# A graph layer's last windows: order of the half norm, the last sum, its write and the division

**Profiler page.** One profiled execution on the slowest core, in us unless ns is written; L12 is line 12 of the kernel. 1 busy time (PEld: TensorE's weight loads), 2 busy tenths in 40 slices (PEclk: granted clock), 3 DMA queues, 4 the chain that ended last, 5 costly groups with the idle time before them and its releaser, 6 DMA issues.

```text
span 4137.9 us, 86114 instructions
## 1 busy us (share of the span) xinstructions
PE 2627.3 (63%) x24555; PEld 2456.7 (59%) x24555; DVE 2503.6 (61%) x8830; ACT 1008.5 (24%) x2034; POOL 2985.3 (72%) x3139
## 2 busy tenths in 40 slices
PE   5566767676766666666745656566666666565655
PEld 3565666565656566666635556565656556565654
DVE  7366666666666666666644665666666566656655
ACT  4122222222222222222212222222222222222221
POOL 1777777777777777777737777777777777777773
PEclk8667675767676766676657676766666676767666
DMA  6333333333333333333333333333333333333331
GB/s 177 118 91 87 93 87 95 90 90 91 89 93 86 95 90 90 90 91 93 83 93 83 89 83 90 88 86 89 84 89 83 90 88 86 87 85 89 83 92 44
DMA packets 322162, 374.33 MB, mean 90 GB/s; under 512 B 188513, under 2 KB 220386, under 8 KB 321986
## 3 DMA queue, kind: packets, MB, share of 16 engines
q0 software_dynamic: 100032, 205.07, 18.3%
q1 hardware_dynamic: 150914, 145.68, 12.7%
q10 hardware_dynamic: 71168, 23.01, 2.2%
HBM read 332.18 MB, written 41.28 MB: 90 GB/s over the span
## 4 chain that ended last, share of the span: by engine, by line
POOL 72%; issue 23%; DVE 2%; PE 1%; POOLq 1%; ACT 0%; DMA 0%; DVEq 0%; ACTq 0%
POOL kv L462 72%; POOLq L460 0%; POOLq L458 0%; PE e_bank L615 0%; PE hid_bank L536 0%; DVE c_h L944 0%; PE q_bank L615 0%; DMA kv<-kv_table,src_slot 0%; DVE rstd L921 0%; DVE ssq L920 0%; PE acc_bank L596 0%; DVE ssq L918 0%; PE e_bank L541 0%; PE no_bank L523 0%; PE hid_bank L615 0%
## 5 line engine op out<-in xcount | busy, mean ns | idle before, releaser
L462 POOL DMA_INDIRECT kv<-kv_table,src_slot x3126 | 2981.4, 954 | 1100.2 <-issue 1009.6
L575 PE MATMUL e_bank<-we_sb,attr 128*128 128x128 f32 x3136 | 761.9, 420 | 1409.0 <-DVE prod L1129 1399.3
L575 PEld LDWEIGHTS e_bank<-we_sb,attr 128*128 128x128 f32 x3136 | 660.9, 311 | 1463.8 <-issue 1453.4
L1129 DVE TENSOR_TENSOR prod<-kv,e_bank 128x512 f32<-128x512 f32 x392 | 269.4, 687 | 1285.0 <-DMA kv<-kv_table,src_slot 1285.0
L596 PE MATMUL acc_bank<-msg,onehot_f 128*80 128x68 f32 x6272 | 824.9, 317 | 1.4 <-ACT onehot_f L753 1.4
L596 PEld LDWEIGHTS acc_bank<-msg,onehot_f 128*80 128x80 f32 x6272 | 798.7, 232 | 1.7 <-ACT onehot_f L753 1.7
L747 ACT ACTIVATE msg<-clip 128x32 f32<-128x32 f32 x392 | 89.9, 229 | 1752.8 <-DVE clip L1144 1752.8
L585 PEld LDWEIGHTS q_bank<-q_win,onehot_t 80*128 80x128 bf16 x9408 | 413.6, 113 | 55.6 <-issue 55.4
L585 PE MATMUL q_bank<-q_win,onehot_t 80*128 80x64 bf16 x9408 | 435.7, 213 | 0.0
L742 ACT COPY onehot_t<-t_bank 80x1024 bf16<-80x1024 bf16 x393 | 394.4, 1004 | 142.7 <-PE t_bank L568 103.0
L753 ACT CAST onehot_f<-onehot 128x640 f32<-128x640 bf16 x392 | 284.1, 725 | 426.4 <-issue 405.8
(11 more groups left out here) (131 smaller groups left out, 2344.8 us busy)
## 6 DMA issues: line engine op xcount, KB each, us to landing
attr<-in_edge_attr_t SPq DMA_DIRECT2D x392, 256.0 KB, 2.8
kv<-kv_table,src_slot POOLq DMA_INDIRECT x3126
q_win<-q_table SPq DMA_DIRECT2D x392, 30.0 KB
sums<-carry ACTq DMA_DIRECT2D x392, 21.2 KB
sums<-zeros SPq DMA_DIRECT2D x8, 850.0 KB, 6.8
nsum<-sums SPq DMA_DIRECT2D x94, 68.0 KB, 2.2
kv_table<-kvq ACTq DMA_DIRECT2D x47, 128.0 KB
q_table<-q_split ACTq DMA_DIRECT2D x47, 96.0 KB
```

The source lines that it names most:

```text
L462: nc.gpsimd.indirect_dma_start(out=kv[:, s, t, :], out_offset=None, in_=kv_table[l][:, :], in_offset=bass.IndirectOffsetOnAxis(ap=src_slot ...
L575: last = pe.matmul(e_bank[:, t::TILES // 2, :], attr[:, s, t * P:(t + 1) * P], we_sb[:, l, :], start=True, stop=True)
L1129: v.tensor_tensor(prod[:], kv[:, s, :, 0:D], e_bank[:], ALU.mult).then_inc(key_used, 1)
```

**Old kernel.**

| | before |
|---|---|
| median of 3 runs | 4133.85 us |
| profiled execution: time, span | 4139.78 us, 4137.9 us |
| busy: GpSimd, TensorE, VectorE, ScalarE | 72%, 63%, 61%, 24% |
| chain that ended last: GpSimd's gathers | 72% |
| the same chain, "issue" | 23% |
| mean granted TensorE clock, of full speed | 0.687 |
| `nsum<-sums` loads, 68 KB: median from issue to landing | 2.2 us |

**Task.**

```python
h = relu(layernorm(x))                       # once, before the layers
for l in range(2):
    Q, K, V = h @ wq, h @ wk, h @ wv         # per node
    Eh = edge_attr @ we                      # per edge
    s = sum(K[src] * Q[dst] * Eh, per head) / sqrt(16)
    score = exp(clip(s, -5, 5))
    wV, Z = segment_sum(V[src] * score, dst), segment_sum(score, dst)
    h1 = layer_norm(h + (wV / (Z + 1e-6)) @ wo + bo) * g1 + be1
    h  = layer_norm(h1 + relu(h1 @ w1 + b1) @ w2 + b2) * g2 + be2
return x + h
```

**Patch.** On VectorE, in the last pass with edges, the norm steps that were dealt out between the operations of group 3 are issued behind the whole group (the last 18 of the first norm's 22 steps fall there). In the first pass without edges, TensorE's `sum_group` of the last group stands at the head of the pass instead of behind `turn_h1` and `project_hidden`; ScalarE's `write_sums` stands at the head instead of behind `copy_h1_t` and `relu_hidden`; VectorE's `divide_sums` stands ahead of `second_norm` instead of behind it.

```diff
 # TensorE
+                        if not edges and first:
+                            sum_group(RING - 1, (l + 1) * GROUPS - 1)
                         for s in range(RING):
 ...
                             if second and s == 0:
                                 project_hidden(l, b, wb)
-                                if not edges and first:
-                                    sum_group(RING - 1, (l + 1) * GROUPS - 1)
 # ScalarE
+                        if not edges and first:
+                            write_sums(l, GROUPS - 1, RING - 1, (l + 1) * GROUPS - 1)
                         for s in range(RING):
 ...
                             if second and s == 0:
                                 relu_hidden(l, b, wb)
-                                if not edges and first:
-                                    write_sums(l, GROUPS - 1, RING - 1, (l + 1) * GROUPS - 1)
 # VectorE
                         if not edges:
                             if third:
                                 split_q(q, wq)
+                            if first:
+                                divide_sums(m, w)
                             if second:
                                 second_norm(l, i - LAG - 1, b, wb, range(NORM_STEPS))
                             if first:
-                                divide_sums(m, w)
                                 first_norm(l, i - LAG, m, w, range(NORM_STEPS))
                             return
 ...
-                            def items(gap):
-
+                            def items(gap, late=False):
+
+                                if last_pass and s == RING - 1 and not late:
+                                    return
                                 if third:
 ...
                             items(7)
                             if first and s == 0:
                                 divide_sums(m, w)
+                            if last_pass and s == RING - 1:
+                                for gap in range(8):
+                                    items(gap, late=True)
```

**Predicted.** The prediction took one chain at each layer's end, from last messages to the norms, as the bound. Savings of 4.75 us (layer 2) and 4.5 us (layer 1) gave 4133.85 - 9.25 = 4124.6 us, range 4121.0 to 4130.5.

**After the run.** Change in run time: -0.26%.

The kernel after takes 4123.56 us (median of 10 runs, 4121.8 to 4124.63), the kernel before 4133.88 us in the same sessions (10 runs, 4132.61 to 4137.28). The ratio is 0.9974, 95% interval 0.9965 to 0.9984: 0.26% faster, some 10.3 us. The forecast was 4124.6 us.

The account below looks back on a forecast made before the run.

Parts of the forecast that it names:

- What bounds the ends: At each layer's end, one chain sets the time: last group's messages, sum, write, load, division, projection, two norms.
- The sum starts 4.5 us earlier, at about 4096 us, since the widening gains 0.7 us: End of layer 2: about 14 small steps leave the last group's messages, so the sum starts near 4096, not 4100.53.
- The load is issued 5.0 us behind the start of the sum: End of layer 2: with the sum starting near 4096, the load is issued at 4101.0 instead of 4105.49.
- Layer 1 gains less, since TensorE must first finish a projection for the next layer: End of layer 1: TensorE's projection for the next layer comes first, so 4.5 us saved against layer 2's 4.75.
- The load lands 2.2 us after its issue: End of layer 2: the load of the sum, issued at 4101.0, lands at 4103.2, ahead of the division.
- Division 0.92 and second norm 5.6 us, covering transposes and projection: End of layer 2, VectorE: division to 4104.1, second norm behind it to 4109.7, then first norm, instead of at 4114.46.
- The second norm's own inputs are ready in time: End of layer 2: second norm's inputs ready by about 4103.7, since the moved half norm runs while the sum does.
- The sum of the savings: Both layer ends together: 4.75 us at layer 2 and 4.5 us at layer 1, 9.25 us saved.
- The other side: the load lands late and a whole second norm is still to do: Both ends: VectorE idles ahead of the division, 5 us more each, 4135 us; chance of any slower result 0.05.

**Why the prediction was right, and which terms it mis-sized.**

**The main cause.** At the end of each layer the last group's sum goes through TensorE, a write and a load before VectorE can divide it, and between the division and the first norm that follows, transposes and a projection keep VectorE idle for 3.85 us. The change makes the load early enough for the division to stand ahead of another item's second norm (5.6 us of VectorE work), under which those 3.85 us then run. It needs both, the early load and the division ahead. With the division alone put ahead, the kernel took 4135.2 us against 4135.1 before. With the whole change but the division, it took 4133.3. With the sum and its write issued first and the division ahead, but the norm's small steps still between the last group's operations, it took 4126.0, that is 9.1 us less than before. The steps moved behind the group bring the remaining part: 1.24 and 1.27 us at the two ends by one trace of each, of which 0.36 us at the second end went with TensorE's clock; the medians alone do not separate this part. From the last group's key product (the first multiplication that VectorE does for a group) to that first norm the kernel before took 23.32 and 23.07 us at the two ends, the kernel after 17.81 and 17.71.

**Point by point.**

- *What bounds the ends.* The prediction took the ends as one chain in which the sum waited, with its inputs ready, for a hidden projection, and the division waited behind a second norm though its load had landed. The trace after bears out both: the sum's matmuls now wait for the widened one-hot (idle 1.28 us, released by ScalarE's cast), and the division for the load (3.00 us). It also took the next layer's gathers to wait for the first end: they start 28.38 us behind the first norm's residual before and 28.39 us after, so that all of that saving went through.
- *The sum starts 4.5 us earlier, at about 4096 us, since the widening gains 0.7 us.* In layer 2 this held. The forecast put the start 4.6 us after the key product, and the sixteen matmuls began 4.53 us after it; the cast began 0.76 us earlier than before (3.75 us after the key product against 4.51). The reason was miscounted: the prediction took about 14 small steps out of the messages, but the trace before has 11 between the key product and the messages, and 7 of them ahead of the clipping of the logits. ScalarE's exp follows the clipping and the cast comes behind it on the same engine; the clipping came 0.77 us earlier (2.23 us after the key product against 3.00), as the cast did. In layer 1 the cast gained 1.14 us. The messages themselves gained 1.33 and 1.71 us (3.06 us after the key product at both ends, against 4.39 and 4.77), more than the sum could use.
- *The load is issued 5.0 us behind the start of the sum.* This is the term that was mis-sized in layer 2. It was read from the kernel before (4100.53 to 4105.49) and measured 4.31 us. There the two matmuls that take over the remainder of the group before ran directly ahead of the sixteen, 0.32 us; in the kernel after they ran at 4083.94, ahead of the messages. And the sixteen took 2.01 us instead of 2.34, with a granted clock of 0.63 over them instead of 0.50. In layer 1, where the clock was 0.50 in both, only the two matmuls' part came.
- *Layer 1 gains less, since TensorE must first finish a projection for the next layer.* This step failed, if in the small. That projection ran from 2071.75 to 2073.02, over before the sum's matmuls at 2073.28, since its own input was also released earlier; layer 1 gained 5.51 us where 4.5 were forecast, more than layer 2's 5.36, and 0.4 us of the miss is the cast's gain of 1.14 us where 0.7 was taken.
- *The load lands 2.2 us after its issue.* The division started 2.34 and 2.43 us after it. The 2.2 us were the median of loads of 68 KB, and this one has 136 KB; the kernel before has two such loads, with a median of 2.4 us.
- *Division 0.92 and second norm 5.6 us, covering transposes and projection.* From the division's start to the residual it took 6.44 us in layer 2 and 6.26 in layer 1, against 6.5. The division's last operation and the norm's first overlap by some 0.1 us.
- *The second norm's own inputs are ready in time.* They were, barely: in layer 2 the feed-forward's last matmul ended at 4093.02, and the second norm began at 4093.13, behind the division's last operation (4092.79, 0.42 us). Two paths now arrive there within 0.2 us of each other, so a faster load alone would gain next to nothing; in layer 1 the feed-forward was ready 0.4 us ahead, at 2080.76 against 2081.15.
- *The sum of the savings.* 9.25 us were forecast; the two stretches gave 10.87 us and the medians 10.3.
- *The other side: the load lands late and a whole second norm is still to do.* It did not come in the change. It is real, though: with only the sum and its write put back, VectorE idled 9.54 us ahead of the division and both stretches were longer than before, by 0.59 and 1.19 us. The kernel took 4136.7 us against 4135.1, a difference that its interval doesn't separate from none, and far from the 5 us at each end that the prediction priced.

The Trainium skill, page "DMA: Bandwidth & Descriptors", section "Anatomy of one DMA — SWDGE (gpsimd) path", gives about 2.0 us fixed for each DMA plus bytes over 436 GB/s, so an estimate of 2.3 us for the load's 136 KB. These transfers are issued by SyncE and ScalarE and not by GpSimd. The load's 2.34 and 2.43 us agree; the write of 21.2 KB was quicker than the fixed part that this page of the Trainium skill gives, 1.52 us from its issue to the issue of the load that waits for it (4088.34 to 4089.86). The measurement decides.

What stays open: the earlier sum and write were not tried by themselves, without the other two parts. An estimate can be had from the run in which only the steps were dealt out again: its feed-forward ended 12.19 us after the key product, and with a second norm of 5.6, a division of 0.92 and 3.85 us of idle behind it the stretch would be 22.6 us, hardly below the 23.07 us before. And why the edge passes took 1994.5 to 1997.9 us in different traces, with no order that follows the changes, was not followed up.

**What to carry to other kernels.**

Where an engine idles for another engine's answer, look for independent work of that engine that can be issued between question and answer; but first see when the question's own input arrives, since an in-order engine that puts the question first also waits first: here the same swap was worth nothing with the load at 14.1 us, and 4.7 us at one end (22.43 to 17.71) with the load at 8.9. Small steps dealt out into gaps can be free while the engine waits for something else (VectorE stands idle for the gathers for 1277.8 us in the page of the kernel after; no run here took the steps out of the loop), and cost time in the one group whose result is waited for: in layer 2, eleven of them taken out ahead of the messages brought these 1.33 us forward, and the cast that the sum waits for 0.76 us. Measure such a change in a stretch between two fixed operations of the trace: the spans of two profiled executions differed by 5 us for other reasons.

**What the runs showed of the hardware.**

The same sixteen matmuls of the last sum took very different times. In the kernel after, at the end of layer 1, the granted clock was 0.66 of full speed ahead of the sum and 0.50 (1.2 GHz) during it, and the sixteen took 2.40 us. With the division put back, at the same place with the same instructions ahead of it, the clock was still 1.00 (2.4 GHz) and they took 1.36 us. Views by stretch, first of the kernel after, the stretch ahead of the sum and the sum (the number behind the busy times is the granted clock, then DMA share and GB/s):

```profile
2071.70:2073.20 1.50, 1.45 (x6) 1.01 (x6) 1.47 (x7) 0.81 (x3) 0.00 (x0) 0.66 0.07 15
2073.20:2075.70 2.50, 2.48 (x18) 2.29 (x17) 2.05 (x14) 0.41 (x2) 0.00 (x0) 0.50 0.18 52
```

and of the kernel with the division put back:

```profile
2069.40:2070.90 1.50, 1.20 (x6) 0.84 (x6) 1.47 (x7) 0.80 (x4) 0.00 (x0) 1.00 0.07 15
2070.90:2072.40 1.50, 1.36 (x16) 1.22 (x16) 1.22 (x9) 0.43 (x3) 0.00 (x0) 1.00 0.00 0
```

The same work thus differed by 1.04 us with the clock that was granted. How much of it a stretch feels depends on what it waits for. With the division put back, the second norm waited for the feed-forward and not for the sum: the stretch of layer 1 was 21.68 us and that of layer 2 22.43, and 0.61 us of this difference lies in the transposes and the hidden projection, 0.38 and 0.83 us there (granted clock 0.88 over them) against 0.60 and 1.22 us in layer 2 (0.50). Differences of 0.36 to 1.04 us are of the size of the effect of the late steps, so a comparison of single ends has to look at the clock first.
